# A scan-bound tower kernel: silu and the turning copies of the first unit in other slots, and the first batch's token products ahead of the scores' spread

### Which function is being tuned?

```python
def mamba_block(x, ...):
    xi, z = split(x @ inproj.T)
    xi = silu(causal_conv(xi) + convb)
    dbc = xi @ xproj.T
    delta = softplus(dbc[..., :DTR] @ dtw.T + dtb)
    dA, bx = exp(delta * A), (delta * xi) * Bm
    h = dA * h + bx                 # step by step over time
    y = sum_n(h * Cm) + Dp * xi
    return y * silu(z) @ outw.T
# forward and, on the flipped sequence, backward; two layers each; then
# logits = x @ gate_w.T; top 6; softmax scores
# lattice_out = sum_k score_k * (x @ W[index_k]); out = layernorm(x + lattice_out @ out_w.T)
```

### What was edited?

Two things. In the first unit, silu (part 1) goes from slot 5 to slot 6, parts 3 and 4 from slot 6 to slot 7, part 6 from slot 7 to slot 8, and the reversal of the rows on ScalarE (`turn_x`, four copies) from slot 8 to slot 5. In the last unit, the token products of the first batch are issued on TensorE ahead of the spread of its scores, which waits for a scan, and ScalarE treats their results ahead of the copy of the spread scores. Work, sizes and buffers stay the same.

```diff
-SECOND_AT, PREP_AT = {0: (0,), 1: (1,), 2: (2,), 3: (3,), 4: (4,), 8: (5,)}, {
-    5: (0, 1), 6: (3, 4), 7: (5, 6), 8: (7, 8)}
+SECOND_AT, PREP_AT = {0: (0,), 1: (1,), 2: (2,), 3: (3,), 4: (4,), 5: (5,)}, {
+    5: (0,), 6: (1,), 7: (3, 4, 5), 8: (6, 7, 8)}
...
# ScalarE, close(b, k)
                 if k == 16:
-                    if b == 0:
-                        keep_scores(0)
                     act.wait_ge(tok_made, b + 1)
                     for half, src in enumerate(prep_bank):
                         nc.scalar.activation(stat_of(b, 1)[:, half * TC:(half + 1) * TC], src[:, TC * D:TC * D + TC],
                                              ACT.Ln, bias=eps).then_inc(tok_log, 1)
                     act.wait_ge(tok_log, 2 * b + 2)
                     nc.scalar.activation(stat_of(b, 2), stat_of(b, 1), ACT.Exp, scale=-0.5).then_inc(tok_rstd, 1)
+                    if b == 0:
+                        keep_scores(0)
...
# TensorE, close(b, k)
                 if k == 15:
-                    if b == 0:
-                        spread_scores(0)
                     pe.wait_ge(gate_low, 2 * b + 2)
                     for c in range(TC):
                         for half, dst in enumerate(prep_bank):
...
                     last.then_inc(tok_made, 1)
+                    if b == 0:
+                        spread_scores(0)
```

### What does the profiler show before the change?

How to read it: one execution, slowest core, us unless ns; L and a number is a source line. 1 busy time by engine, 2 the same in 40 slices (tenths; PEclk the granted TensorE clock), 3 DMA queues, 4 the chain that set the end, 5 groups by cost and what they waited for, 6 DMA issues and landing times.

```text
span 610.2 us, 6316 instructions
## 1 busy us (share of the span) xinstructions
PE 448.4 (73%) x1786; PEld 173.1 (28%) x1786; DVE 539.0 (88%) x524; ACT 328.4 (54%) x454; POOL 484.3 (79%) x231
## 2 busy tenths in 40 slices
PE   4579886676877668776758677666679726999995
PEld 2246322221222223222212222222244213233432
DVE  5656978899999999999999999999998999689684
ACT  1348877486557547755854686476744522222121
POOL 5432659989979997997999799889968966466881
PEclk9997996888788697879788886978779866899998
DMA  7712947997987899799879989997987879048001
GB/s 111 41 55 73 226 119 210 231 240 203 227 210 192 245 199 238 187 242 217 191 219 220 226 198 250 211 196 201 238 212 188 220 184 233 21 101 193 2 1 35
DMA packets 34182, 106.90 MB, mean 175 GB/s; under 512 B 6384, under 2 KB 8432, under 8 KB 34032
## 3 DMA queue, kind: packets, MB, share of 16 engines
q1 hardware_dynamic: 33648, 106.11, 72.5%
q0 software_dynamic: 512, 0.53, 2.6%
HBM read 89.32 MB, written 8.91 MB: 161 GB/s over the span
## 4 chain that ended last, share of the span: by engine, by line
DVE 27%; issue 27%; PE 23%; POOL 10%; DMA 5%; ACT 5%; DVEq 1%; SPq 1%; POOLq 0%; ACTq 0%
DVE u L1359 13%; PE u L1929 8%; DVE arena L1377 6%; POOL arena L686 6%; DVE arena L1373 3%; DMA stack<-lo 2%; PE y L1730 2%; DMA arena<-dl_hbm 1%; PE p_bank L1546 1%; POOL arena L507 1%; POOL arena L658 1%; PE u L1756 1%; ACT arena L1013 1%; DMA arena<-in_table,idx_u 1%; POOL arena L502 1%
## 5 line engine op out<-in xcount | busy, mean ns | idle before, releaser
L686 POOL TENSOR_TENSOR arena<-arena 128x1024 f32<-128x1024 f32 x128 | 301.0, 2365 | 39.8 <-DVE arena L1377 29.2
L1377 DVE TENSOR_TENSOR_SCAN arena<-arena,u 128x1024 f32<-128x1024 f32 x112 | 256.1, 2287 | 17.6 <-ACT arena L1013 6.2
L1013 ACT ACTIVATE arena<-arena,a_cur 128x1024 f32<-128x1024 f32 x110 | 125.8, 1147 | 102.4 <-DMA arena<-dl_hbm 102.1
L1756 PE MATMUL u<-stack,sel 128*128 128x512 f32 x216 | 103.7, 567 | 98.4 <-DVE arena L1377 83.0
L1359 DVE TENSOR_TENSOR u<-u,arena 128x1024 f32<-128x1024 f32 x112 | 135.3, 1208 | 4.5 <-PE u L1573 3.0
L1756 PEld LDWEIGHTS u<-stack,sel 128*128 128x128 f32 x216 | 41.1, 225 | 187.2 <-DVE arena L1377 136.6
L1730 PE MATMUL y<-arena,cst 128*32 128x512 f32 x512 | 81.5, 726 | 12.7 <-POOL arena L686 12.7
L1929 PE MATMUL u<-arena 128*64 128x512 f32 x256 | 59.3, 607 | 1.0 <-DVE arena L1499 1.0
L721 POOL TENSOR_TENSOR arena<-arena 128x1024 f32<-128x1024 f32 x12 | 28.3, 2363 | 14.1 <-PE u L1929 14.1
L692 POOL TENSOR_TENSOR arena<-arena 128x1024 f32<-128x1024 f32 x16 | 37.9, 2372 | 1.5 <-DMA arena<-uu_hbm 1.4
L1373 DVE TENSOR_TENSOR_SCAN arena<-u,arena 128x1024 f32<-128x1024 f32 x16 | 36.4, 2273 | 0.0
(11 more groups left out here) (378 smaller groups left out, 696.0 us busy)
## 6 DMA issues: line engine op xcount, KB each, us to landing
arena<-dl_hbm SPq DMA_DIRECT2D x126, 512.0 KB, 5.7
arena<-uu_hbm SPq DMA_DIRECT2D x16, 512.0 KB, 6.9
arena<-x_hbm SPq DMA_DIRECT2D x16, 512.0 KB, 11.9
dl_hbm<-arena SPq DMA_DIRECT2D x8, 512.0 KB, 4.7
stack<-hi SPq DMA_DIRECT2D x16, 256.0 KB, 6.9
stack<-lo SPq DMA_DIRECT2D x16, 256.0 KB, 8.2
uu_hbm<-arena SPq DMA_DIRECT2D x7, 512.0 KB, 5.0
wraw<-in_wpack SPq DMA_DIRECT2D x4, 385.5 KB
```

The lines of the kernel that those rows point to most:

```text
L686: nc.gpsimd.tensor_tensor(hst[t % H_RING], hst[t % H_RING], crep[unit[1]], ALU.mult).then_inc(hc_done, 1)
L1013: nc.scalar.activation(decay, dta[t % A_RING], ACT.Exp, scale=a_cur[:, g:g + 1]).then_inc(dta_ready, 1)
L1377: nc.vector.tensor_tensor_scan(hst[s % H_RING], dta[s % A_RING], u_pair[s % 2][:, :], 0.0, ALU.mult, ALU.add).then_inc(scan_done, 1)
L1756: last = nc.tensor.matmul(u_pair[t % 2][:, half * H:(half + 1) * H], sel[:, SEL + g * P:SEL + (g + 1) * P], stack[b][:, o:o + H], start=Tr ...
```

### What were the times without the change?

| | before |
|---|---|
| median of 3 runs | 611.24 us (609.41 to 611.54) |
| profiled execution, its own time | 612.03 us |
| its span in the trace | 610.2 us |
| mean granted TensorE clock | 0.86 |
| VectorE busy | 539.0 us (88%) |
| GpSimd busy | 484.3 us (79%) |
| TensorE busy | 448.4 us (73%) |
| ScalarE busy | 328.4 us (54%) |
| bytes moved by DMA | 106.90 MB, mean 175 GB/s |

### Did it help?

The kernel needs nearly the same time, 0.44% less.

| | before | after |
|---|---|---|
| median of 18 runs each, in turn | 610.82 us (609.02 to 614.06) | 607.10 us (605.67 to 614.05) |
| ratio after/before | | 0.9956, 95% interval 0.9936 to 0.9976 |
| span of the profiled execution | 610.2 us | 607.5 us |
| VectorE busy | 539.0 us | 539.0 us |
| ScalarE busy | 328.4 us | 329.1 us |

The change made the kernel faster by 0.44% (2.7 us by the ratio). The ratio is not the quotient of the two medians, which is 0.9939; the verdicts here go by the ratio and its interval. No engine does less work: only waits went. The prediction expected 1.4 us less; applied to 611.24 us, the ratio gives 608.6 us, inside the forecast range, and the median measured in the same series as the 610.82, 607.10 us, lies 0.5 us under its low end.

A forecast was written before the change was run, and what follows sets the result against it. VectorE was taken to set the pace in the first unit, with 97% busy DMA engines behind and GpSimd's product on the last stage's path. 611.2 - 1.7 + 0.3 = 609.8 us, range 607.6 to 612.0.

The forecast's parts named there:

- The wait of 2.80 us goes: First unit, VectorE before the scan at 87.41 us: with the decay put ahead of silu, the 2.80 us should go.
- A new wait of about 1.3 us two scans later: First unit: silu, step sizes and logarithm come closer together on ScalarE, so a later scan waits about 1.3 us, a loss.
- The waits of 0.73 and 0.71 us go: First unit, VectorE before the scans at 98.61 and 102.73 us: these two waits for ScalarE's decay should mostly go.
- The full DMA engines take back 1.2 of 2.9 us: Behind the first unit's changed stretch: DMA 97% busy, transfers only 1 to 2 us earlier, so 1.7 us of 2.9 kept.
- the three waits that it named: First unit, VectorE waiting for ScalarE's late decays: 2.80 us before the scan at 87.41, 0.73 before 98.61, 0.71 before 102.73.
- its discount: The first unit's gain of 2.9 us cut to 1.7 us for the busy DMA engines behind it.
- The last stage gives nothing directly: Last stage: token products fill TensorE's idle 3.62 us, but GpSimd's product to the state sums sets the path; gain about nothing.
- The clock in the last stage costs 0.3 us: Last stage: TensorE idle about 4 us before the state sums; a later clock rise costs up to 2 us, 0.3 taken.

### Why was the prediction right in its direction and short in its size?

**The main cause.** The kernel became 0.44% faster, 2.7 us, because in the first unit silu and the parts behind it are done a slot later, so that silu and its table load no longer stand ahead of a decay that VectorE is due to use. Before, VectorE waited 2.80 us there. Moving silu and the parts behind it by a slot, and nothing else, gave a ratio of 0.9958 (0.9930 to 0.9987), against 0.9956 for the whole change; the token products' place alone gave 1.0015 (0.9984 to 1.0046), and that of the turning copies alone 1.0015 (0.9995 to 1.0035). Making the wait at this place longer by 5.2 us, with four more table loads, made the kernel 5.4 us slower (3.4 to 7.4 us by the interval), so a wait there reaches the end.

How the gain is made up is read from the traces. By the starts of the scans, in the second trace of the whole change, the eighth scan gains 2.7 us, the tenth loses 1.5, the eleventh and the twelfth gain 0.6 each, and the four behind them 0.7 together: 3.1 us in all. So the wait that silu had caused, less its new price, is under half of the stretch's gain; the rest comes at the scans behind, where the parts that follow silu are done.

**The wait of 2.80 us goes: right.** It is absent in all three kernels that move silu's slot (the whole change, the first unit's slots alone, silu's slots without the turning copies).

**A new wait of about 1.3 us two scans later: right, a little small.** It measured 1.61 and 1.62 us with the turning copies moved. Without them moved it was 1.22 us, and 1.27 us more came one scan later.

**The waits of 0.73 and 0.71 us go: right, with half of the reason.** The prediction laid the first to the turning copies and gave no cause for the second. With the copies alone in the new slot the 0.73 us went and 0.50 us appeared one step later, the other wait stayed at 0.72 us, and the time did not move (ratio 1.0015, 0.9995 to 1.0035): ScalarE then only sat idle 4.18 us for GpSimd's input product. With silu's slots moved, that product runs right behind the step sizes and ends 2.5 us sooner, and the wait of 0.71 us is gone. That the product's new place is what takes this wait away is read from the traces; it was not tried by itself.

**The full DMA engines take back 1.2 of 2.9 us: wrong, and this is the step that failed.** The prediction saw the DMA engines 97% busy behind the stage and let them swallow over a third of the gain, with transfers that start only 1 to 2 us sooner. Those for the step sizes start 0.3 us sooner, but the store of the input product and those queued behind it start 2.1 to 2.5 us sooner (the first at 97.43 instead of 99.93 us), and nothing is swallowed: the stretch from the fifth to the sixteenth scan was 44.14 us before and is 41.70 and 41.02 us with the change, 2.4 and 3.1 us less, where 1.7 was forecast. It was 40.81 us with only the first unit's slots changed, and 40.98 us with silu's alone among them. The decays that wait for DMA data start with it: at 105.90 and 112.99 us in the second trace of the whole change, against 109.05 and 116.72 before.

The prediction also took VectorE to stop only at the three waits that it named. Ahead of the fourteenth and fifteenth scans stood 0.58, 0.79 and 0.25 us more, the first and the last behind decays fed by DMA. It put these at nothing; the four steps there took 15.57 us before and take 14.71 and 14.86 us with the change. So the 2.9 us that it had before its discount lie close to the measured 2.7 us in part by luck: its three waits less the new one give 2.4 us by the scans' starts, and the rest of the 3.1 us is from waits that it had not counted.

**The last stage gives nothing directly: right.** With the token products ahead of the spread, VectorE's wait of 0.84 us ahead of the token sums is gone, and the time stays (ratio 1.0015, 0.9984 to 1.0046). GpSimd's last state product ends the wait for the state sums as before (after 3.62 us of idle time instead of 0.45), and they are on the path.

**The clock in the last stage costs 0.3 us: no such cost shows.** The fear was that TensorE, idle for 3.6 us ahead of the state sums, would come to its upper clock level later. The stage from the last scan to the end took 96.85 us before, and 95.50, 96.48 and 95.15 us in three traces with the products ahead. But it also took 95.32, 95.48, 95.26 and 96.49 us in kernels whose last stage was as before. By windows of 1 us, the level rises 7.7 to 8.2 us after the start of the last scan in the five traces of 95.15 to 95.50 us, and 10.1 to 10.8 us after it in the three of 96.48 to 96.85 us; both come with either order. So the 1.35 us that this stage is shorter in the first trace of the whole change is not shown to belong to the change.

**What stays open.** The first unit's slots alone measured 0.9981 (0.9954 to 1.0008), less than silu's slots alone, though its trace has the shortest stretch of all (40.81 us). The intervals overlap, and the runs of one kernel differ among themselves by 0.5 to 2%; whether the turning copies' place costs anything beside silu's was not settled. Nor were silu and the parts behind it moved one by one, so their shares of the gain are not shown by a run. What decides when the clock rises was not tried either.

### What carries over to other kernels?

Where one engine in program order both feeds the pacing engine and prepares later work, put the feed ahead of any batch whose inputs may be late: here 3.33 us of idle time followed by a long batch cost the pacing engine 2.80 us. Moving filler into that idle slot was worth nothing by itself here; by the traces the next producer in the chain (GpSimd's input product) had to come sooner too. Before discounting a gain for busy DMA engines, look at whether the transfers themselves start sooner with it, and before crediting a stage at the end with a gain, compare several executions: here it took 95.3 to 96.9 us in five kernels in which it is the same.

### What did the runs show of the hardware?

Table loads on ScalarE ran back to back, 1.28 us each and 1.28 to 1.30 us from start to start; four of them lengthened the wait behind them by 5.2 us. The granted clock of TensorE can be at its upper level while the engine is idle and at the lower one while it is busy. A window of the kernel with only the turning copies moved (TensorE's busy time stands behind the comma, the granted clock third from the end):

```profile
510.00:512.00 2.00, 0.00 (x0) 0.00 (x0) 2.00 (x2) 0.00 (x0) 0.88 (x1) 1.00 1.07 242
```

and two of the second trace of the whole change:

```profile
514.00:518.00 4.00, 4.00 (x18) 0.84 (x19) 2.50 (x8) 0.00 (x0) 2.35 (x2) 0.50 0.35 78
518.00:520.00 2.00, 2.00 (x10) 0.53 (x8) 2.00 (x3) 0.00 (x0) 2.00 (x1) 0.75 0.00 0
```

In the first the engine ran nothing for 2 us at the upper level. In the other trace it was nearly idle from 510 to 514 us (0.38 of 4.00 us busy), then 100% busy from 514 to 518 us at the lower level, until the clock rose in the window from 518 us. The first trace of the same kernel had the lower level throughout from 506 to 520 us.
